# Delta layer of a fused kernel: the round's pieces in another order, key norms and the steps to M in halves

## What was changed

The work is the same; the pieces come in another order, and some are cut in two.

- `O` stands right behind `S`, ahead of `ab`; `ogT` stands between the projections 2 and 3, and `decay` too. For this the `ab` sums go to p_tr[0] in place of p_small.
- ScalarE's part of `proj` is split into the square sum (`sq`) and the copies (`copy`). The key norms (`root`: floor on DVE, power on GpSimd) and the products with them (`kh`) are made for two sequences at a time; the first half's root no longer waits for the projections 2 and 3.
- `qkT`, `kk`, `MnT`, `M` and the first masked copy `W0` go in halves over two banks each, and all four output products `attn` lie between them, ahead of level 1. Before, two of them stood in levels 2 and 3.
- `bv` moves into level 1; the statistics of `z` become pieces of their own, `stats`, in the levels.
- `proj` on TensorE takes the eight products with xT_hi first and waits for xT_lo only behind them.

```diff
--- before.py
+++ after.py
@@ -206,10 +206,11 @@
         pair4 = [p[:, :].rearrange("p (s n) -> p s n", s=GB) for p in p_pair]
         tr4 = [p[:, :].rearrange("p (s n) -> p s n", s=GB) for p in p_tr]
         halves = [p[:, 0:2 * P].rearrange("p (s n) -> p s n", s=2) for p in (p_wide, p_tr[1])]
-        p_ab_row = p_small[0:2, :].rearrange("p (s n) -> p s n", s=GB)
-        p_ab_parts = p_small[0:LO_ROW + 2, :].rearrange("p (s n) -> p s n", s=GB)
-        p_ab = p_small[:, 0:2 * GB].rearrange("p (s z) -> p s z", z=2)
+        kk_halves = [p[:, 0:2 * P].rearrange("p (s n) -> p s n", s=2) for p in (p_small, p_tr[0])]
+        p_ab_row = p_tr[0][0:2, :].rearrange("p (s n) -> p s n", s=GB)
+        p_ab_parts = p_tr[0][0:LO_ROW + 2, :].rearrange("p (s n) -> p s n", s=GB)
         p_a0 = p_tr[1][:, 0:GB]
+        p_ab = p_tr[0][:, 0:2 * GB].rearrange("p (s z) -> p s z", z=2)
 
         names = """consts_in mask_in w_ident w_in b_in bo_in res_done w_hi_done w_lo_done w_ab_zero w_ab_done ab_low_done ab_sum_done bank_written seeded filled
             xT_ps xT_hi_done xT_lo_done ab_ps ab_row_done abT_ps row_zero proj_ps sq_done floor_done proj_done ab_done rn_done kbv_done
@@ -233,16 +234,19 @@
 
 
 
-        ORDER = [
-            ("xT", 0, False), ("xT", 1, False), ("KS", 0, True), ("proj", 0, False), ("U", 0, True),
-            ("xT", 2, False), ("proj", 1, False), ("PT", 0, True), ("xT", 3, False), ("S", 0, True),
-            ("ab", 0, False), ("proj", 2, False), ("proj", 3, False), ("decay", 0, False), ("O", 0, True),
-            ("qkT", 0, False), ("ogT", 0, True), ("kk", 0, False), ("attn", 0, True), ("M", 0, False),
-            ("attn", 1, True), ("Y", 1, False), ("z", 0, True), ("X", 1, False)]
-        for i in range(2, LEVELS):
-            ORDER += [("Y", i, False)]
-            ORDER += [("attn", i, True)] * (i < GB) + [("z", i - 1, True)] * (i - 1 < GB) + [("norm", i - 2, True)] * (i - 2 < GB)
-            ORDER += [("X" if i < LEVELS - 1 else "inverse", i, False)]
+        def order(text):
+
+            pieces = []
+            for word in text.split():
+                what, i = word.rstrip("'").split(".")
+                pieces.append((what, int(i), word.endswith("'")))
+            return pieces
+
+
+        ORDER = order("""
+            xT.0 xT.1 KS.0' proj.0 sq.0 copy.0 U.0' xT.2 proj.1 sq.1 copy.1 PT.0' xT.3 S.0' O.0' ab.0 root.0 proj.2 sq.2 copy.2 ogT.0' decay.0 kh.0
+            proj.3 sq.3 root.1 qkT.0 qkT.1 copy.3 attn.0' A.0 kh.1 kk.0 attn.1' MnT.0 qkT.2 qkT.3 qkA.0 z.0' M.0 W0.0 attn.2' z.1' kk.1 attn.3' MnT.1 M.1 W0.1
+            Y.1 bv.0 z.2' X.1 Y.2 z.3' stats.0' X.2 Y.3 stats.1' norm.0' X.3 Y.4 stats.2' norm.1' X.4 Y.5 stats.3' norm.2' X.5 Y.6 norm.3' inverse.6""")
 
         def dequants(*tiles):
             return [("dequant", tile, False) for tile in tiles]
...
@@ -470,13 +478,15 @@
                 nc.scalar.activation(xT_hi[:, s, :, :], tr4[s % 2], ACT.Copy).then_inc(s_["xT_hi_done"], 1)
                 seed(c, g, s)
 
-            def proj(c, g, s):
+            def square(c, g, s):
                 n = GROUPS * c + g
 
                 act.wait_ge(s_["proj_ps"], GB * n + s + 1)
                 wait(act, s_["sq_done"], GB * n + s)
                 nc.scalar.activation(sq[:, :], p_pj[s % 2][:, P:2 * P], ACT.Square,
                                      accum_out=ss[:, s:s + 1]).then_inc(s_["sq_done"], 1)
+
+            def copy_(c, g, s):
                 nc.scalar.activation(qkv[:, s, :], p_pj[s % 2][:, 0:3 * P], ACT.Copy)
                 nc.scalar.activation(gate[g][:, s, :], p_pj[s % 2][:, 3 * P:4 * P], ACT.Sigmoid).then_inc(s_["proj_done"], 1)
 
...
@@ -569,44 +578,54 @@
                 dve.wait_ge(s_["ab_low_done"], GROUPS * c + g + 1)
                 nc.vector.tensor_tensor(ab_sum[:, :, :], p_ab_row, ab_low[:, :, :], ALU.add).then_inc(s_["ab_sum_done"], 1)
 
+            def root(c, g, h):
+                n = GROUPS * c + g
+                half = slice(2 * h, 2 * h + 2)
+                dve.wait_ge(s_["sq_done"], GB * n + 2 * h + 2)
+                nc.vector.tensor_scalar(ss_floor[:, half], ss[:, half], 1e-24, None, ALU.max).then_inc(s_["floor_done"], 1)
+
             def decay(c, g, _):
                 n = GROUPS * c + g
-                dve.wait_ge(s_["sq_done"], GB * n + GB)
-                nc.vector.tensor_scalar(ss_floor[:, :], ss[:, :], 1e-24, None, ALU.max).then_inc(s_["floor_done"], 1)
-
                 dve.wait_ge(s_["abc_ps"], n + 1)
                 nc.vector.tensor_copy(a_first[:, :, 0], p_a0).then_inc(s_["a_first_done"], 1)
                 nc.vector.tensor_tensor_scan(DT[g][:, :, :].rearrange("p s n -> p (s n)"), p_wide[:, :],
                                              ident4[:, :, :].rearrange("p s n -> p (s n)"), 0.0, ALU.mult, ALU.add).then_inc(s_["scan_done"], 1)
 
-                dve.wait_ge(s_["proj_done"], GB * n + GB)
-                dve.wait_ge(s_["rn_done"], 2 * n + 2)
-                k = qkv[:, :, P:2 * P]
-                nc.vector.tensor_tensor(kb[:, :, :], k, rnb[:, :].unsqueeze(2).to_broadcast([P, GB, P]), ALU.mult).then_inc(s_["kbv_done"], 1)
-                nc.vector.tensor_tensor(khat[g][:, :, :], k, rn[:, :].unsqueeze(2).to_broadcast([P, GB, P]), ALU.mult).then_inc(s_["kbv_done"], 1)
-
-            def qkT_(c, g, _):
+            def kh(c, g, h):
+
+                n = GROUPS * c + g
+                half = slice(2 * h, 2 * h + 2)
+                dve.wait_ge(s_["proj_done"], GB * n + 2 * h + 2)
+                dve.wait_ge(s_["rn_done"], 4 * n + 2 * h + 2)
+                k = qkv[:, half, P:2 * P]
+                nc.vector.tensor_tensor(kb[:, half, :], k, rnb[:, half].unsqueeze(2).to_broadcast([P, 2, P]), ALU.mult).then_inc(s_["kbv_done"], 1)
+                nc.vector.tensor_tensor(khat[g][:, half, :], k, rn[:, half].unsqueeze(2).to_broadcast([P, 2, P]), ALU.mult).then_inc(s_["kbv_done"], 1)
+
+            def A_(c, g, _):
 
                 n = GROUPS * c + g
                 dve.wait_ge(s_["a_first_done"], n + 1)
                 nc.vector.tensor_tensor_scan(A[g][:, :, :].rearrange("p s n -> p (s n)"), p_wide[:, :],
                                              a_first[:, :, :].rearrange("p s n -> p (s n)"), 0.0, ALU.mult, ALU.add).then_inc(s_["scan_done"], 1)
+
+            def bv_(c, g, _):
                 nc.vector.tensor_tensor(bv[g][:, :, :], qkv[:, :, 2 * P:3 * P], ab[:, :, 1:2].to_broadcast([P, GB, P]), ALU.mult).then_inc(s_["kbv_done"], 1)
 
-            def kk(c, g, _):
-
-                n = GROUPS * c + g
-                dve.wait_ge(s_["kk_ps"], n + 1)
+            def MnT_(c, g, h):
+
+                n = GROUPS * c + g
+                two = slice(2 * h, 2 * h + 2)
+                dve.wait_ge(s_["kk_ps"], 2 * n + h + 1)
                 dve.wait_ge(s_["scan_done"], 2 * n + 1)
-                nc.vector.scalar_tensor_tensor(MnT[:, :, :], tr4[0], -1.0, DT[g][:, :, :], ALU.mult, ALU.mult).then_inc(s_["MnT_done"], 1)
-
-            def M(c, g, _):
-
-                if isinstance(c, int) and (c, g) == (0, 0):
+                nc.vector.scalar_tensor_tensor(MnT[:, two, :], kk_halves[h], -1.0, DT[g][:, two, :], ALU.mult, ALU.mult).then_inc(s_["MnT_done"], 1)
+
+            def W0(c, g, h):
+
+                if isinstance(c, int) and (c, g, h) == (0, 0, 0):
                     dve.wait_ge(s_["w_ident"], LEVELS)
                     dve.wait_ge(s_["mask_in"], 16)
-                wait_apart(dve, s_["M_ps"], GROUPS * c + g + 1, settled)
-                nc.vector.copy_predicated(W[0][:, :, :], mask[:, 0:1, :].to_broadcast([P, GB, P]), wide).then_inc(s_["W0_done"], 1)
+                wait_apart(dve, s_["M_ps"], 2 * (GROUPS * c + g) + h + 1, settled)
+                nc.vector.copy_predicated(W[0][:, 2 * h:2 * h + 2, :], mask[:, 0:1, :].to_broadcast([P, 2, P]), halves[h]).then_inc(s_["W0_done"], 1)
 
             def Y(c, g, i):
 
...
@@ -653,6 +672,9 @@
                     wait(dve, s_["x1_out"], 16 * n)
                 dve.wait_ge(s_["attn_ps"], GB * n + s + 1)
                 nc.vector.tensor_tensor(z[:, s, :], p_pj[s % 2][:, :], x_res[g][:, s, :], ALU.add).then_inc(s_["z_done"], 1)
+
+            def stats_(c, g, s):
+                n = GROUPS * c + g
                 dve.wait_ge(s_["z_done"], GB * n + s + 1)
                 nc.vector.bn_stats(stats[:, s, :], z[:, s, :]).then_inc(s_["stats_done"], 1)
                 wait_apart(dve, s_["stats_done"], GB * n + s + 1, settled)
...
@@ -719,19 +741,20 @@
                 n = GROUPS * c + g
                 if isinstance(n, int) and n == s == 0:
                     pe.wait_ge(s_["w_lo_done"], 2)
-                pe.wait_ge(s_["xT_lo_done"], GB * n + s + 1)
+                pe.wait_ge(s_["xT_hi_done"], GB * n + s + 1)
                 pe.wait_ge(s_["seeded"], GB * n + s + 1)
                 out, cols = p_pj[s % 2][:, :], slice(0, PROJ)
                 for k in range(KT):
```

(109 more changed lines are left out.)

## The computation

```python
x = _layernorm(x + _L0_attn_ref(x, ...), axis=-1)
...
def _L0_attn_ref(x, Wq, bq, Wk, bk, Wv, bv, Wa, ba, Wb, bb, Wg, bg, Wo, bo):
    q = x @ Wq + bq
    kr = x @ Wk + bk
    k = kr / jnp.maximum(jnp.linalg.norm(kr, axis=-1, keepdims=True), 1e-12)
    v = x @ Wv + bv
    alpha = jax.nn.sigmoid(x @ Wa + ba)
    beta = jax.nn.sigmoid(x @ Wb + bb)
    gate = jax.nn.sigmoid(x @ Wg + bg)
    def step(S, inp):
        Sk = jnp.einsum('bij,bj->bi', S, k_t)
        S_new = a * (S - b * (Sk[:, :, None] * k_t[:, None, :])) + b * (v_t[:, :, None] * k_t[:, None, :])
        o = jnp.einsum('bi,bij->bj', q_t, S_new) * g_t
        return (S_new, o)
    ...
    return o @ Wo + bo
```

## The kernel as it stood

| what | value |
|---|---|
| median of three runs | 2592.81 us |
| the profiled execution, its own time | 2591.87 us |
| its span | 2589.9 us |
| busy in the span: PE, DVE, ACT, POOL | 2477.6, 1631.4, 1262.1, 665.7 us |
| delta layer, stretch 500 to 600 us: busy PE, DVE, ACT, POOL | 95.31, 57.02, 45.72, 28.21 us |
| granted TensorE clock in that stretch | 1.00 of full speed |
| stretch 900 to 1000 us (MLP): busy PE, DVE | 100.00, 64.72 us |

### Profiler output for the unedited kernel

One profiled execution on the slowest core, in us unless ns is written; L12 is line 12 of the kernel. 1 busy time (PEld: TensorE's weight loads), 2 busy tenths in 40 slices (PEclk: granted clock), 3 DMA queues, 4 the chain that ended last, 5 costly groups with the idle time before them and its releaser, 6 DMA issues. The chain is left out here.

```text
span 2589.9 us, 38373 instructions
## 1 busy us (share of the span) xinstructions
PE 2477.6 (96%) x13080; PEld 2036.8 (79%) x13080; DVE 1631.4 (63%) x2836; ACT 1262.1 (49%) x2417; POOL 665.7 (26%) x1027
## 2 busy tenths in 40 slices
PE   6999999999998999999999999999999969999998
PEld 5878878878876788888888888888888748888886
DVE  2456556556568666666666666767666646776666
ACT  3444444444444453434434343443434357777775
POOL 2122222222222112121111202111121115555555
PEclk8999999999998999999999999999999979999999
DMA  4111210210233002020010202002020142222331
GB/s 128 49 66 35 95 65 32 97 65 32 97 113 119 1 17 82 1 98 0 33 64 16 81 0 91 6 17 80 16 81 0 51 158 98 97 97 97 119 108 65
DMA packets 100799, 166.35 MB, mean 64 GB/s; under 512 B 18372, under 2 KB 21572, under 8 KB 100612
## 3 DMA queue, kind: packets, MB, share of 16 engines
q1 hardware_dynamic: 94496, 163.48, 18.4%
q10 hardware_dynamic: 6244, 2.11, 0.4%
HBM read 115.25 MB, written 50.33 MB: 64 GB/s over the span
## 5 line engine op out<-in xcount | busy, mean ns | idle before, releaser
L1156 ACT ACTIVATE quant_g_hi<-quant_bank,kept_beta,kept_gamma 128x512 fp32r<-128x512 f32 x192 | 150.6, 785 | 395.6 <-PE quant_bank L1298 395.6
L1129 POOL TENSOR_SCALAR quant_var<-quant_mv 128x1 f32<-128x1 f32 x256 | 56.9, 222 | 1002.0 <-DVE quant_mv L1200 1002.0
L1281 PE MATMUL quant_bank<-kept_W_hi,quant_h_hi 128*128 128x512 f32 x768 | 305.4, 398 | 0.3 <-DVE quant_h_lo L1189 0.3
L1282 PE MATMUL quant_bank<-kept_W_lo,quant_h_hi 128*128 128x512 f32 x768 | 303.5, 395 | 0.0
L1283 PE MATMUL quant_bank<-kept_W_hi,quant_h_lo 128*128 128x512 f32 x768 | 303.4, 395 | 0.0
L1198 DVE BATCH_NORM_STATS2 quant_stats<-quant_bank 128x6 f32<-128x512 f32 x192 | 133.9, 697 | 196.4 <-PE quant_bank L1283 196.4
L1624 DVE TENSOR_TENSOR mlp_g_lo<-mlp_p_h,mlp_g_hi 128x512 fp32r<-128x512 f32 x256 | 176.4, 689 | 113.8 <-ACT mlp_p_h L1564 113.3
L1563 ACT ACTIVATE mlp_g_hi<-mlp_p_h,mlp_b 128x512 fp32r<-128x512 f32 x256 | 177.5, 693 | 69.8 <-PE mlp_p_h L1664 62.5
L1308 PE MATMUL quant_bank<-quant_g_hi,kept_W_hi 128*128 128x512 f32 x512 | 205.2, 401 | 0.0
L1309 PE MATMUL quant_bank<-quant_g_hi,kept_W_lo 128*128 128x512 f32 x512 | 202.5, 396 | 0.0
L1310 PE MATMUL quant_bank<-quant_g_lo,kept_W_hi 128*128 128x512 f32 x512 | 202.4, 395 | 0.0
(11 more groups left out here) (236 smaller groups left out, 6146.0 us busy)
## 6 DMA issues: line engine op xcount, KB each, us to landing
delta_x_in<-L_attn_x_d SPq DMA_DIRECT2D x16, 1024.0 KB, 6.4
delta_x_res<-L_attn_x_d SPq DMA_DIRECT2D x16, 1024.0 KB, 7.5
x_d<-delta_z SPq DMA_DIRECT2D x16, 1024.0 KB, 5.1
kept_x_in<-x_d SPq DMA_DIRECT2D x16, 1024.0 KB, 5.4
quant_y<-x_d SPq DMA_DIRECT2D x16, 1024.0 KB, 5.0
x_d<-quant_y SPq DMA_DIRECT2D x16, 1024.0 KB, 4.4
mlp_x_in<-x_d SPq DMA_DIRECT2D x16, 1024.0 KB, 9.3
mlp_x_res<-x_d SPq DMA_DIRECT2D x16, 1024.0 KB, 7.8
```

What stands on the lines that cost most here:

```text
L1156: nc.scalar.activation(g_hi[m][:, k, :], tr[k][:, :], ACT.Gelu, bias=beta[:, b, k:k + 1], scale=gamma[:, b, k:k + 1])
L1281: mm(out, x_hi, W_hi[2 * b][:, k, :], start=False, stop=False, skip_group_check=True)
L1282: mm(out, x_hi, W_lo[2 * b][:, k, :], start=False, stop=False, skip_group_check=True)
```

## A guess before measuring

TensorE was taken to set the time, losing only waits for VectorE and ScalarE. Net 1.53 + 0.5 - 0.25 - 0.2 = 1.6 us a round, 16 x 1.6 = 25 us saved: 2568 us, range 2553 to 2585 us.

## On the chip

Change in run time: -1.5%.

The changed kernel took 2553.47 us (median of 4 runs, 2550.52 to 2555.69) against 2592.23 us (4 runs): ratio 0.9846, 95% interval 0.9829 to 0.9863. It is 38.8 us faster; the ratio on the 2592.81 us of before gives 2552.9 us. The profiled execution took 2550.52 us, with a span of 2548.8 us (before 2589.9).

A forecast was written before the change was run, and what follows sets the result against it.

The forecast's parts named there:

- The change takes no matmul away, so only waits can go: On TensorE, which sets the time where the change acts: only its waits for VectorE and ScalarE can go.
- The three waits for ogT_lo, khat and the qkT copies: TensorE's waits of 0.65, 0.62 and 0.26 us a round were taken as gone, 1.53 us.
- Another 0.5 us: Estimated gain a round from short gaps at kk, M and level 1, hidden in the rows by overlapping matmuls.
- The wait of level 5 stays: TensorE's wait for the last mask copy in level 5, 0.30 us a round, was to remain.
- Output products in the waits cost 0.25 us more than in the levels: An attn costs 0.58 us in a level, an estimated 0.7 us elsewhere; for two, 0.25 us a round given back.
- New waits of 0.2 us between the half steps: Half steps depend on each other by copies of two engines; an estimated 0.2 us of new waits.
- The last round loses about 1 us: In the last round, dequantising steps stand in VectorE's way to decay, losing about 1 us of the gain.
- The start was counted as one more round: The net 1.6 us a round was multiplied by 16 rounds, giving 25 us.
- The way to the other side: VectorE late ahead of qkT, every half step waiting: 2.6 us new waits a round, 2609 us; slower given 0.07.

## Afterwards

### Why the prediction was right in its direction and too small in its size

The forecast was 25 us saved, 2568 us with a range of 2553 to 2585 us; 38.8 us were saved, and the ratio puts the time at 2552.9 us, just below that range. Prices of waits below are "from start to start": the time between the starts of two matmuls, less what it is where nothing waits.

**Main cause.** TensorE sets the time of the delta layer, and the change takes away its waits for VectorE and ScalarE. Five waits a round that the wait list shows (for ogT_lo, for khat, for the third qkT copy, in level 5 and ahead of level 1) are gone, 2.96 us from start to start, and a sixth of 0.31 us ahead of kk that it does not show. In the changed kernel the list is empty but for 0.3 us from 100 to 700 us. The period of a round (mean of rounds 3 to 14) fell from 48.64 to 45.99 us, and 14 rounds at 2.54 us on average make 35.6 of the 41.2 us that the two spans differ by.

**No part does it alone, and the parts do not add.** With one part at a time put back in the changed kernel, a round gets longer by 4.6 us with the key norms whole (50.58 us; 2625.71 us in all, slower than before the change), by 2.3 with the output product O and its transposes back in their late place (2588.60 us), by 1.6 with kk and M whole (2579.42), by 1.2 with the output products 2 and 3 back in the levels (2569.42), by 0.17 with projections that wait for the low half (2556.13). That is 9.8 us for a gain of 2.65; with the norms whole 1.2 us of it, and with the output late 0.3, go with a lower granted clock. Each wait was covered by another piece: the output product O stood behind projection 3 and hid most of the chain square, root, keys. Moved away alone, in the kernel before, it made the time 2654.16 us, 2.4% slower, because a wait of 0.66 us became one of 2.65 and the granted clock fell behind it in every round.

**Point by point.**

- "The change takes no matmul away, so only waits can go": right; 13080 matmuls before and after.
- The three waits for ogT_lo, khat and the qkT copies are gone: right. But the terms were mis-sized, and this is the step that failed: idle time as the price of a wait. The forecast took 1.53 us for these three from the idle column; from start to start they cost 0.88 + 0.83 + 0.42 = 2.13 us. The idle column falls short by some 0.17 us each time the matmuls run dry. The Trainium skill, "TensorE: Matmul & The Clock Gate", section "Single matmul latency", gives a single bf16 matmul a constant part of about 166 ns at full clock beside its columns. The same page, section "Step-by-step: what each phase is for", has the drain of one matmul overlap the fill of the next, so that only a matmul by itself pays for it. The trace agrees, for f32 passes: 0.27 us long, with starts 0.11 us apart, a difference of 0.16 us.
- Another 0.5 us, an estimate with no row behind it, was taken for short gaps at kk, M and level 1 that the rows hide. Gone are 0.31 us at kk and 0.37 at level 1, 0.68 us; at M nothing waited. Level 1's gap was not hidden: the list of the kernel before shows it with 2.7 us in 14 rounds.
- The wait of level 5 stays: wrong. It was shown as 0.30 us, cost 0.46, and is gone. In the kernel before, VectorE had z 3 with its statistics and a norm in level 4, and from one first mask copy to the next it took 3.08 us (544.07 to 547.15), where the level takes TensorE 2.62. In the changed kernel z 3 is done earlier, and VectorE is idle 0.2 us in each level. With two output products put back in levels 2 and 3 the wait did not return; moving z 3 by itself was not tried.
- Output products in the waits cost 0.25 us more than in the levels: nearly right as a term, 2 x (0.775 - 0.61) = 0.33 us. But it was booked as a loss beside gains of other parts; put back in the levels, they lose 1.2 us a round, because they cover the copies around kk and M.
- New waits of 0.2 us between the half steps, an estimate too: too small. About 0.5 us was found, 0.3 at the second half of level 1 and 0.2 at the first half of kk, none of it in the wait list.
- The projections that start on the high half were left out of the sum: 0.17 us.
- Per round: 2.96 + 0.31 + 0.17 - 0.33 - 0.5 = 2.6 us, measured 2.65, forecast 1.6. The three named waits make 0.60 us of what the forecast lacks, level 5 0.46, the other gains 0.35; new waits and output products take back 0.38. So part of the miss was cancelled by another.
- The last round loses about 1 us, since the dequantising steps of the next layer stand in VectorE's way: right in kind, too small. It takes 49.7 us, 3.7 over a steady one. VectorE waits for a DMA of quantised weights, and the state product on TensorE for VectorE:

```profile
715.93 1.89 DVE L700 SCALAR_TENSOR_TENSOR delta_rows<-delta_rows,delta_scale 128x512 f32<-128x512 int32 x3 [7.75 <-DMA delta_rows<-L_ffn_qweights_d]
717.74 0.68 DVE L647 TENSOR_TENSOR delta_wU<-delta_p_pair,delta_DT 128x512 f32<-128x512 f32 x1
...
718.48 0.49 PE L894 MATMUL delta_p_pair<-delta_khat,delta_wU 128*128 128x128 f32 x2 [3.35 <-DVE delta_wU L647]
```

- The start was counted as one more round, 1.6 us. It gained 5.0 us: with no former round to fill in, the chain of norms was bare (a wait of 2.57 us), and the clock fell behind it. With the norms whole in the changed kernel the start took 49.8 us, as before the change (49.6), against 44.6. The kernel before, then the changed one; the clock is the value ahead of the last two:

```profile
40.00:42.00 2.00, 0.00 (x0) 0.00 (x0) 2.00 (x4) 0.00 (x0) 0.49 (x2) 1.00 0.03 8
42.00:44.00 2.00, 1.52 (x7) 1.19 (x7) 2.00 (x3) 0.49 (x1) 0.00 (x0) 0.61 0.00 0
44.00:46.00 2.00, 1.50 (x7) 0.96 (x6) 0.14 (x1) 1.44 (x3) 0.00 (x0) 0.53 0.00 0
```

```profile
42.00:44.00 2.00, 1.39 (x11) 0.96 (x9) 0.60 (x2) 0.87 (x2) 0.88 (x1) 1.00 0.00 0
```

- The way to the other side (VectorE late at every half step, 2609 us) did not happen. The danger was real but lay elsewhere: in taking a filler away from the chain of norms, and in the clock that goes with a long wait. In the steady rounds the granted clock is 1.00 before and after, so it has no share in the gain there.

### What to carry to other kernels

Price a wait of TensorE from the start of the last matmul to the start of the next, less the same distance where nothing waits; the idle column alone came out 0.94 us of 2.96 too low here, and a wait of 0.31 us was in no list. When a piece is moved, ask which chain it was hiding in its old place: one move alone lost 61 us that the whole set turned into 39 us of gain. A schedule of many waits is to be tried as a set, and its parts told apart by undoing each, not by adding up single gains.

### What the runs showed of the hardware

The granted clock of TensorE can double what a wait costs, and not in every round. With the output product moved early alone, in the kernel before, a wait of 2.65 us stood in each round, and the clock fell behind it each time: in one round it read 0.57 and 0.50 (that is 1.2 instead of 2.4 GHz), 6.8 us in all. Rounds 2 and 3, with the least time at the lower clock (mean 0.97), took 51.3 to 51.4 us, the later ones (mean 0.91 to 0.93) 52.7 to 53.1. With the key norms for all four sequences at once, in the changed kernel, the same wait of 3.45 us left the clock at 1.00 in one round (period 49.39 us) and at 0.59 and then 0.84 in the next (50.82 us); it fell in 13 of 15 rounds. With the output product and its transposes put back to their late place in the changed kernel, a wait of 1.7 us stood in every round and the clock fell behind two of the first fourteen (49.57 against 47.9 to 48.3 us). The waits of 0.66 us in the kernel before never lowered it. The Trainium skill, "TensorE: Matmul & The Clock Gate", section "HAM oscillation — how this bites in real kernels", tells of a loop in which a wait for DMA ahead of each tile makes every tile start at the lower clock; here, with waits for VectorE, most rounds did so, and some with the same wait did not.
